# Two graph layers on one core: three blocks loaded one panel ahead, two more panel sums on VectorE, three blocks left unsplit

## What was changed

Blocks (0,2), (0,3) and (1,3) are loaded among those of the panel before their own; (0,2) is multiplied in stage 1 and (0,3) and (1,2), (1,3) in stage 2. Of panel 2, VectorE adds six blocks and TensorE sums two (before: four and four). Blocks (4,2), (5,3) and (5,1) are multiplied whole in fp32, with their y in one buffer, `kept_y`, which each of the panels 4, 5 and 7 fills in turn once the blocks of the one before have been multiplied. The additions of b0 to the features of panels 4 to 7 move from `scale_features` to stage 7.

```diff
--- before.py
+++ after.py
@@ -36,6 +36,8 @@
 STATS1, MOMENTS1, SHIFT1, NORMALISE1, STORE1, BIAS1 = 8, 10, 12, 16, 18, 14
 
 
+AHEAD = {(0, 2): 3, (0, 3): 6, (1, 3): 1}
+
 AGAIN = {(4, 0), (5, 0), (5, 1)} | {(6, I) for I in range(4)} | {(7, I) for I in range(6)}
 
 ORDER = [6, 5, 0, 4, 3, 2, 1, 7]
@@ -43,18 +45,20 @@
 LATE_ORDER = ("c6 u47 c5 u57 c0 u67 c4 u61 c3 l60 c2 l50 c1 l00 c7 "
               "l40 l61 l51 l30 l01 l20 l41 l10 l31 l70 l21 l11 l71")
 
-LATE_WHOLE = {(LAST, I) for I in (0, 4, 3, 2, 1, 7)}
+LATE_WHOLE = {(LAST, I) for I in (0, 4, 3, 2, 1, 7)} | {(4, 2), (5, 3), (5, 1)}
+
+KEPT = [J for J in range(WHOLE, NP) if any(b[0] == J for b in LATE_WHOLE)]
 CHUNKS_IN = {4: 2, 5: 2, 6: 4}
 
-ADDED = {0: 0, 1: 0, 2: 4, 3: 6, 4: 8, 5: 8, 6: 8}
+ADDED = {0: 0, 1: 0, 2: 6, 3: 6, 4: 8, 5: 8, 6: 8}
 SUMMED = [t for t in ADDED if ADDED[t] < NP]
 GROUPS = P // 32
 
 EARLY_ORDER = [
     "s00 s10 s20 s30 s40 s50 s60 s70 r0",
-    "s01 s11 s21 u00 u01 s31 s41 s51 s61 s71 r1",
-    "u02 u11 u10 s42 s52 s62 p2 s72 r2",
-    "u12 u03 u13 u22 u21 s63 p3 s73 u20 r3 u23",
+    "s01 s11 s21 u00 s31 u01 s41 u02 s51 s61 s71 r1",
+    "u11 u10 u12 u03 s62 p2 s72 r2 u13",
+    "u22 u21 s63 p3 s73 u20 r3 u23",
 ]
 STAGE_7 = "u07 u17 u66 u65 u27 u64 u63 u37 u62 u60"
 ROWSUM_BEHIND = 2
@@ -114,6 +118,10 @@
     for t in range(FROM_ROWS):
         row = [Load(J, t, J, None if (J, t) in AGAIN else use_of[(J, t)]) for J in range(NP)]
         again = [Load(t - 1, I, None, use_of[(t - 1, I)]) for I in range(t - 1, -1, -1) if (t - 1, I) in AGAIN]
+        row = [l for l in row if (l.J, t) not in AHEAD]
+        for (J, I), left in AHEAD.items():
+            if I == t + 1:
+                row.insert(len([l for l in row if l.I == t]) + len([l for l in row if l.I > t]) - left, Load(J, I, J, use_of[(J, I)]))
         out.append(row[:2] + again + row[2:])
     chunks = [Load(None, I, chunk=c) for I in range(FROM_ROWS, NP) for c in range(2 * T)]
     for t, count in CHUNKS_IN.items():
@@ -241,7 +249,7 @@
         part = work[:, :]
         z = work[:, 0:2 * B].rearrange("p (s c) -> p s c", s=2)
         agg = work[:, 2 * B:4 * B].rearrange("p (s c) -> p s c", s=2)
-        fold_f, last_scaled = sb("fold_f", [P, B]), sb("last_scaled", [P, T * F])
+        fold_f, kept_y = sb("fold_f", [P, B]), sb("kept_y", [P, T * F])
         w0_sb, w1_sb = sb("w0_sb", [F, F]), sb("w1_sb", [F, F])
         b0_sb, b1_sb = sb("b0_sb", [P, T * F]), sb("b1_sb", [P, T * F])
         ident = sb("ident", [P, P])
@@ -321,6 +329,10 @@
 
             return bank[ORDER[2 + k]][:, 0:F]
 
+        def kept_until(J):
+
+            return 1 + max(u.index for u in [u for st in stages for u in st] + flow if u.whole and u.J == J)
+
         def diagonals_before(u):
 
             return u.I + 1 if u.layer == 0 and u.I < FROM_ROWS else 1 + [v for v in order_of_diagonals if v.J == v.I].index(u)
@@ -328,6 +340,8 @@
         whole_ident = ident[:, :]
         ident_wide = bass.AP(whole_ident.tensor, whole_ident.offset, [whole_ident.ap[0], [0, T], [1, P]])
         order_of_diagonals = [u for st in stages for u in st if u.J == u.I] + [u for u in flow if u.J == u.I]
+
+        row_block = {(l.J, l.I): l for row in load_stages for l in row if l.degree_pos is not None}
 
         block = ctx.enter_context(nc.Block())
 
@@ -567,7 +581,7 @@
                 if l.degree_pos == 1:
                     vec.wait_ge(folded, sum(ADDED[r] == NP for r in range(l.I)))
                     vec.wait_ge(part_summed, sum(0 < ADDED[r] < NP for r in range(l.I)))
-                    other = load_stages[l.I][0]
+                    other = row_block[(0, l.I)]
                     vec.wait_ge(block_in[other.slot], other.arrived)
                     first = slot_of(other.slot)
                 else:
@@ -613,7 +627,10 @@
 
                 vec.wait_ge(x_in[t], 16)
                 vec.wait_ge(dinv_ready, t + 1)
-                y = scaled[:, t, :] if t < WHOLE else fold_f[:, :] if t < LAST else last_scaled[:, :]
+                y = scaled[:, t, :] if t < WHOLE else kept_y[:, :] if t in KEPT else fold_f[:, :]
+                if t in KEPT[1:]:
+                    vec.wait_ge(whole_used, kept_until(KEPT[KEPT.index(t) - 1]))
+                    vec.wait_ge(y_ready, KEPT[KEPT.index(t) - 1] - WHOLE + 1)
                 for k in range(T):
                     last = nc.vector.tensor_scalar(y[:, k * F:(k + 1) * F], feat[:, t, k * F:(k + 1) * F],
                                                    dinv[:, columns(t)][:, k:k + 1], None, ALU.mult)
@@ -630,6 +647,12 @@
                     nc.vector.tensor_tensor(low, y, high.bitcast(f32), ALU.subtract).then_inc(y_ready, 1)
                 if t == 0:
                     vec.wait_ge(consts_in, 80)
+                if t < WHOLE:
+                    add_bias0(t)
+
+            def add_bias0(t):
+                if t >= WHOLE:
+                    vec.wait_ge(y_ready, t - WHOLE + 1)
                 link(nc.vector.tensor_tensor(feat[:, t, :], feat[:, t, :], b0_sb[:, :], ALU.add))
 
             def residual(e, tiles=range(T)):
@@ -733,7 +756,8 @@
                 pending = [u for u in stages[t] if not u.whole]
                 chain = [(SAVE_AT, save_rowsum), (SAVE_AT if t <= WHOLE else SCALE_AT, scale_features)] if t >= 1 else []
                 needs_y = [u.position for u in stages[t] if u.J == t - 1][:1]
-                for n, l in enumerate(load_stages[t]):
+                in_order = [row_block[b] for b in AHEAD if b[1] == t] + [l for l in load_stages[t] if (l.J, l.I) not in AHEAD]
+                for n, l in enumerate(in_order):
 
 
                     while chain and (n >= chain[0][0] or l.position > needs_y[0]):
@@ -761,6 +785,8 @@
                     save_rowsum(LAST)
                 if n == 6:
                     scale_features(LAST)
+                if n >= 6:
+                    add_bias0(n - 6 + WHOLE)
                 if not u.whole:
                     lo_use(u, 0)
                     lo_use(u, 1)
@@ -835,7 +861,7 @@
                 pe.wait_ge(block_in[u.load.slot], u.load.arrived)
                 if u.J == u.I:
                     pe.wait_ge(diagonal_ready, diagonals_before(u))
-                y = scaled[:, u.J, :] if u.J < WHOLE else last_scaled[:, :]
+                y = scaled[:, u.J, :] if u.J < WHOLE else kept_y[:, :]
                 for k in range(T):
                     last = nc.tensor.matmul(bank[u.I][:, :], y[:, k * F:(k + 1) * F],
                                             slot_of(u.load.slot)[:, k * B:(k + 1) * B], start=opens(u.I),
@@ -912,7 +938,6 @@
                 last.then_inc(proj_ready, 1)
 
             pe.wait_ge(consts_set, 2 + GROUPS)
-            row_block = {(l.J, l.I): l for row in load_stages for l in row if l.degree_pos is not None}
             for items in program[:FROM_ROWS]:
                 for item in items:
                     if isinstance(item, Use):
```

## The computation

```
x: 4096 x 128, adj: 4096 x 4096, all float32

A_hat = adj + I;  deg = sum(A_hat, axis=1);  d = rsqrt(deg)
h  = (d[:, None] * A_hat * d[None, :]) @ x
x1 = layernorm(x + h @ W.T + b0)                         # no scale, no shift
scale = 1 / (sum(adj, axis=1) + beta)
g  = scale[:, None] * (adj @ x1 + beta[:, None] * x1)
out = layernorm(x1 + g @ kernel + b1)
```

## Baseline

| | before |
|---|---|
| median time | 477.23 us |
| profiled execution: its time / its span | 477.97 us / 476.2 us |
| granted TensorE clock, mean | 0.97 |
| TensorE busy | 439.8 us (92%) |
| VectorE busy | 358.2 us (75%) |
| ScalarE busy | 245.5 us (52%) |
| DMA | 161.43 MB, mean 339 GB/s |
| VectorE addition of b0 to one panel (L633) | 0.70 us |

### One profiled run, no edit

One profiled execution on the slowest core, in us unless ns is written; L12 is line 12 of the kernel. 1 busy time (PEld: TensorE's weight loads), 2 busy tenths in 40 slices (PEclk: granted clock), 3 DMA queues, 4 the chain that ended last, 5 costly groups with the idle time before them and its releaser, 6 DMA issues.

```text
span 476.2 us, 5020 instructions
## 1 busy us (share of the span) xinstructions
PE 439.8 (92%) x1760; PEld 287.4 (60%) x1760; DVE 358.2 (75%) x548; ACT 245.5 (52%) x321; POOL 38.2 (8%) x46
## 2 busy tenths in 40 slices
PE   4688979999998996999999999899999999999994
PEld 0022414344465555566786667678778888888873
DVE  0020618379699799777568779899999998999793
ACT  1000000003447037633557778868979788888871
POOL 1010101010100200020000210100010010101011
PEclk9859989999998998999999999999999999999997
DMA  8999999899995999999758778989999999997001
GB/s 340 414 418 419 423 416 420 319 420 387 421 363 200 404 418 396 408 424 420 301 193 337 276 284 326 350 297 356 365 383 366 396 374 399 355 410 293 22 1 45
DMA packets 24648, 161.43 MB, mean 339 GB/s; under 512 B 2864, under 2 KB 3376, under 8 KB 5552
## 3 DMA queue, kind: packets, MB, share of 16 engines
q1 hardware_dynamic: 23472, 159.15, 84.1%
q10 hardware_dynamic: 1152, 1.97, 1.1%
HBM read 159.01 MB, written 2.10 MB: 338 GB/s over the span
## 4 chain that ended last, share of the span: by engine, by line
PE 59%; DVE 15%; DMA 13%; SPq 4%; issue 4%; ACT 3%; POOL 0%; DVEq 0%; ACTq 0%; POOLq 0%
PE bank L840 14%; PE bank L856 14%; PE bank L858 13%; PE bank L857 13%; DVE work L576 6%; DMA blocks<-adj_in 6%; DMA staging_blocks<-adj_in 5%; DVE low_blocks L583 5%; PE bank L910 2%; DMA blocks<-rows_in 2%; SPq L352 2%; PE bank L873 2%; ACT hi_a L423 2%; DVE low_early L583 1%; PE bank L898 1%
## 5 line engine op out<-in xcount | busy, mean ns | idle before, releaser
L583 DVE TENSOR_TENSOR low_blocks<-blocks,hi_a 128x1024 fp32r<-128x1024 f32 x166 | 197.2, 1215 | 21.5 <-ACT hi_a L423 21.0
L423 ACT ACTIVATE hi_a<-blocks 128x1024 fp32r<-128x1024 f32 x166 | 166.6, 1051 | 41.9 <-PE bank L858 35.1
L856 PE MATMUL bank<-hi_a,hi_x 128*128 128x512 f32 x256 | 103.1, 403 | 2.3 <-DVE low_blocks L583 2.3
L858 PE MATMUL bank<-hi_a,lo_x 128*128 128x512 f32 x256 | 99.8, 390 | 0.0
L857 PE MATMUL bank<-low_blocks,hi_x 128*128 128x512 f32 x256 | 99.7, 390 | 0.0
L840 PE MATMUL bank<-blocks,scaled 128*128 128x512 f32 x200 | 88.2, 594 | 0.0
L840 PEld LDWEIGHTS bank<-blocks,scaled 128*128 128x128 f32 x200 | 37.6, 190 | 43.5 <-issue 42.3
L856 PEld LDWEIGHTS bank<-hi_a,hi_x 128*128 128x128 f32 x256 | 48.1, 188 | 16.3 <-DVE low_blocks L583 5.9
L857 PEld LDWEIGHTS bank<-low_blocks,hi_x 128*128 128x128 f32 x256 | 48.1, 188 | 10.1 <-issue 1.0
L858 PEld LDWEIGHTS bank<-hi_a,lo_x 128*128 128x128 f32 x256 | 48.1, 188 | 10.2
L856 PE MATMUL bank<-hi_a,hi_y 128*128 128x512 f32 x104 | 45.9, 441 | 7.2 <-DVE low_early L583 4.0
(11 more groups left out here) (98 smaller groups left out, 373.1 us busy)
## 6 DMA issues: line engine op xcount, KB each, us to landing
blocks<-adj_in SPq DMA_DIRECT2D x120, 1024.0 KB, 6.0
early_blocks<-adj_in SPq DMA_DIRECT2D x12, 1024.0 KB, 14.7
staging_blocks<-adj_in SPq DMA_DIRECT2D x5, 1024.0 KB, 11.0
blocks<-rows_in SPq DMA_DIRECT2D x5, 1024.0 KB, 8.6
late_y_blocks<-adj_in SPq DMA_DIRECT2D x4, 1024.0 KB, 6.1
feat<-x_in SPq DMA_DIRECT2D x8, 256.0 KB, 13.0
out<-work ACTq DMA_DIRECT2D x7, 256.0 KB, 3.6
late_y_blocks<-rows_in SPq DMA_DIRECT2D x1, 1024.0 KB, 16.6
```

The source lines that it names most:

```text
L423: nc.scalar.activation(hi_a[:, half % NHI, :], slot_of(u.load.slot)[:, h * HALF:(h + 1) * HALF], ACT.Copy).then_inc(hi_ready, 1)
L583: nc.vector.tensor_tensor(low_of(u.load.slot)[:, here], slot_of(u.load.slot)[:, here], hi_a[:, half % NHI, :].bitcast(f32), ALU.subtract). ...
L856: nc.tensor.matmul(dst[:, :], hf, ha, start=start and kk == 0, stop=False)
L858: last = nc.tensor.matmul(dst[:, :], lf, ha, start=False, stop=done)
```

## A guess before measuring

It took DMA, then queued TensorE work to bound the first third, VectorE from 120 to 200 us, TensorE from 200 on. Terms -4 - 2 + 2 = -4 us gave 473.2 us; predicted 473.5, range 469 to 479.

## Measured

The kernel now needs 1.9% more time.

The change made the kernel slower: 487.11 us (median of 4 runs, 485.99 to 488.4) against 477.59 us (the median of the kernel before with a fourth run added), ratio 1.0187 with a 95% interval of 1.0153 to 1.0221. The interval lies far from 1, so the loss is clear of the scatter; its size is 7 to 11 us. The profiled execution took 487.99 us, its span is 486.1 us.

What follows compares the result with a forecast made beforehand.

Steps and rivals of the forecast that it cites:

- strongest way to the other side: Blocks loaded ahead delay their host panels' ends by 2.5 us each, saved TensorE time becomes DMA waits: 480 us; slower 0.18.
- 6.9 us are freed in front of the row sums of panel 3, 4 come through: Taking (1,2) and (0,3) ahead of panel 2's row sums frees 6.9 us before panel 3's; nearly full DMA leaves 4 us.
- The two further additions fall into idle time: Two further additions on VectorE, 2.29 us each, were to fall where it is mostly idle.
- Unsplit blocks and late b0 additions bring 2 us on VectorE and cost 2 us on TensorE: Where VectorE sets the pace, 7.3 us and some 2 us saved, counted as 2; three whole blocks cost TensorE 2.0 us.

## Review

### Why the prediction was wrong

The prediction said 473.5 us (469 to 479), some 4 us faster; the change made it 487.11 us, 9.5 us slower.

**The main cause: blocks loaded ahead delay the row sums of the panel they are put in.** The kernel before with nothing changed but the loads of (0,2), (0,3) and (1,3) took 484.81 us against 477.98, a ratio of 1.0131 (1.0098 to 1.0163), 6.8 of the 9.5 us. In the stretch from 20 to 80 us DMA is full (share 1.02, 412 to 423 GB/s), so 1 MB put in front of the last block of a panel takes 2.5 us of it. With these loads alone moved, panel 1 has one such block and its row sums started 2.5 us later (51.87 against 49.36); panel 2 had two more loads in front of its last one and started 4.3 us later (74.91 against 70.57). In the changed kernel they start at 51.77 and 76.31 us. Everything behind hangs on these in a row: row sums, scaled features, the blocks that use them, the next row sums. The prediction named this as its strongest way to the other side, gave it 2.5 us for a block and 480 us in all, but it gave a slower kernel a chance of 0.18 and put no term for it into the sum. And 480 us was 7 us too low: the price had nothing in it for a TensorE that is slower behind its longer waits.

**The step that failed first: "6.9 us are freed in front of the row sums of panel 3, 4 come through".** The prediction took two whole blocks (3.45 us each) out of the run of five ahead of these sums and put them into an idle stretch. It did not follow where they land: they now stand ahead of the row sums of panel 2. Panel 2's sums came at 76.31 us (before 70.57). And from there to those of panel 3 it took 25.5 us, more than the 24.5 before, with 6.9 us less of whole blocks between. TensorE now waited 4.77 us for VectorE, whose five additions of panel 3 start only after the features of panel 2 are scaled, and from the end of that wait to the row sums it took 8.3 us and not 5.4, as the sums took 1.93 us each (before 1.04) and the block behind them 4.84 us (before 3.70). The prediction blamed the loads of panel 3 for what would not come through; TensorE waited for none of them here:

```profile
87.70 1.07 PE L899 MATMUL bank<-late_y_blocks,ones 128*32 128x512 f32 x8
93.53 1.93 PE L899 MATMUL bank<-work,ones 128*32 128x512 f32 x8 [4.77 <-DVE work L590]
95.24 1.93 PE L899 MATMUL bank<-blocks,ones 128*32 128x512 f32 x8
```

In the kernel before the last of these additions, and TensorE's sum of them, stood at

```profile
85.45 2.29 DVE L576 TENSOR_TENSOR work<-work,blocks 128x2048 f32<-128x2048 f32 x1
```

```profile
89.71 1.04 PE L873 MATMUL bank<-work,ones 128*32 128x512 f32 x8
```

The additions ended at 87.7 us, 2 us before TensorE came to them. So with the row sums of panel 2 where they were, 2 us was the most that a shorter queue could bring there, not 4.

**The order of TensorE's work was not the cause.** With (1,2) and (0,3) put back behind the row sums of panel 2 and all else as changed, the kernel took 490.82 us, 3.7 us more than with the change, and these sums started only 0.4 us earlier (75.92): their last block had not arrived before 73.2 us. So filling the wait for DMA with blocks pays where the loads ahead have made that wait longer. With the unsplit blocks and the late b0 additions taken out of the change, the loads ahead, the new order and the six additions together cost 6.8 us, as much as the loads alone: what the order brings with the two blocks, it seems to give back elsewhere. One such place is seen in the trace of the changed kernel: (0,2) used to fill the wait for panel 1's features, and now TensorE stands idle there for 3.0 us, and the next block takes 6.69 us, where a whole block takes 3.6:

```profile
55.83 6.69 PE L866 MATMUL bank<-blocks,scaled 128*128 128x512 f32 x8 [3.01 <-DVE scaled L635]
```

What the new order would bring with the loads in their old places, as far as it is possible there, was not measured.

**"The two further additions fall into idle time" held, but with no time to spare.** With them alone the kernel took 478.64 us against 477.98, a ratio of 1.0013 (0.9999 to 1.0028); in the trace of that kernel TensorE waited 1.43 us for the last of them.

**"Unsplit blocks and late b0 additions bring 2 us on VectorE and cost 2 us on TensorE" failed in its first half.** The sum had them at nothing. Alone they cost 4.1 us (482.07 against 477.98, ratio 1.0088, 1.0059 to 1.0117); taken out of the changed kernel they leave 484.3 us in place of 487.11. The cost on TensorE is there: a whole block takes 3.43 us, a split one 12 x 0.23 = 2.8 us. The gain is not: in the kernel with these two parts alone VectorE was busy 10.1 us less between 120 and 256 us, but waited 9.3 us more for ScalarE and 5.2 us more for loads, and TensorE's own waits went from 8.0 to 8.9 us. They were also gathered into two waits of 4.8 and 3.8 us, ahead of the row sums of panels 5 and 6. Around the first the granted clock was 0.50 for 10 us, with row sums of 1.86 us instead of 1.05 and a block of 6.71 us instead of 3.68, 3.8 us lost on these two. VectorE was nearly always busy in the kernel before, but as it gets less to do it runs behind ScalarE, which in the same stretch stands at sums of chunks that wait for their loads. The chain of the kernel before went that way already, through a load of such a chunk for 11.56 us from 162.31 and then ScalarE, where the prediction had VectorE setting the pace. In the kernel with these two parts alone, ScalarE's sum and VectorE's next low part read:

```profile
186.52 1.91 ACT L442 ACTIVATE blocks<-blocks 128x2048 f32<-128x2048 f32 x1 [3.64 <-DMA blocks<-rows_in]
```

```profile
189.51 2.36 DVE L597 TENSOR_TENSOR low_early<-early_blocks,hi_a 128x1024 fp32r<-128x1024 f32 x2 [6.04 <-ACT hi_a L437]
```

The Trainium skill, "PSUM — Partial Sum Buffer", section "Engine vs sequencer instructions", says that the queues of ScalarE and VectorE are strict FIFO; the trace agrees, as ScalarE's high parts start only when the chunk sum ahead of them has had its load (waits of 3.64 and 2.38 us for the loads of two such sums in that kernel). Moving these sums two blocks back on ScalarE left the time within its scatter (481.66 us against 482.07), and left 17.9 of the 20.5 us that VectorE waited for ScalarE, so this part of the cause is argued from the trace and not shown. The late b0 additions were not tried apart from the unsplit blocks.

**The clock was left out of the sum.** In the places shown here TensorE waited more and was slower behind. With the loads ahead alone it was busy 5.78 of 10 us from 65 to 75, had a granted clock of 0.50 (1.2 GHz) from 75 to 80, and took 20.02 us for five blocks that took 17.41 before. That is 2.6 of the 8.8 us by which this execution (486.76 us) is longer than that of the kernel before (477.97). In the changed kernel the slower sums and the slower block behind the wait of 4.77 us cost 2.9 us more. The Trainium skill, "TensorE: Matmul & The Clock Gate", section "HAM oscillation — how this bites in real kernels", describes matmuls slowed to half the clock after waits for DMA; the trace agrees, with 0.50 granted behind such a stretch, and here no single wait in it was longer than 2.08 us.

### What to carry to other kernels

Where loads fill the DMA queues and a chain hangs on the last block of each group, ask of every load that is moved ahead which group's last block it now stands in front of: here it cost about its transfer time there (2.5 us for one load, 4.3 us for two). Work taken out of one engine's queue is worth at most the distance to the next chain that ends beside it; read that one too (here VectorE's additions, done 2 us before TensorE asked for them) before counting the whole of it. And relief for a busy engine seems to pay only if it is not itself waiting for another: look at what ends its idle time, and at the length of the single waits that are left.

### What was not expected of the hardware

- The price of a wait on TensorE can be more than the wait: a block of 3.68 us took 6.71 us behind a wait of 4.75 us, and five blocks 20.02 instead of 17.41 us behind a stretch in which TensorE was busy 5.78 of 10 us, though no single wait in it was longer than 2.08 us.
- Few long waits went with a lower clock than more short ones: with the unsplit blocks and late b0 additions alone, 8.6 us in two waits and a mean clock of 0.94 over 136 us; in the kernel before, 8.0 us in six waits and 0.97. This is one execution of each, and the mean clock of the kernel before over the whole span varied from 0.956 to 0.978 between executions, so it is a hint and not shown.
